# Attention's first units in the block order 0, 0, 0, 1, 0, 1, 1, 1 in place of 0, 0, 0, 0, 1, 1, 1, 1

### What is the reference?

```python
x = x + gnn0(layernorm(x), adj, ...)                     # 3327 rows of 128
x = x + ffn0(layernorm(x)[None], ...)[0]                 # the attention, below
x = x + gnn1(layernorm(x), adj, ...)
x = x + ffn1(layernorm(x)[None], ...)[0]                 # 32 experts, the best one for each row

# ffn0: 4 heads n, 4 experts e of each head, head width 32, s = t = 3327
sx = einsum('bsh,ndh->bnsd', x, hl_w) + hl_b
q = einsum('bnsd,neod->bneso', sx, wq)
k = einsum('bnsd,nod->bnso', sx, wk)
v = einsum('bnsd,nod->bnso', sx, wv)
scores = einsum('bnesd,bntd->bnest', q, k) * d ** 0.5 + causal
att = softmax(scores, axis=-1)
qkv = einsum('bnest,bntd->bnesd', att, v)
```

### Which lines change?

The fourth and the fifth unit change places: the first unit of block 1 (head 0) runs before the last unit of block 0 (head 3). All that is worked out from the list of units (tiles, groups of maxima, the schedule between them, buffers) follows it.

```diff
-    BLOCKS = (0, 0, 0, 0, 1, 1, 1, 1, 2, 2, 2, 3, 3, 3, 3, 4, 4, 4, 4, 5, 6, 5, 6, 5, 6, 5, 6, 2)
+    BLOCKS = (0, 0, 0, 1, 0, 1, 1, 1, 2, 2, 2, 3, 3, 3, 3, 4, 4, 4, 4, 5, 6, 5, 6, 5, 6, 5, 6, 2)
```

### Where does the old version spend its time?

One profiled execution on the slowest core, in us unless ns is written; L12 is line 12 of the kernel. 1 busy time (PEld: TensorE's weight loads), 2 busy tenths in 40 slices (PEclk: granted clock), 3 DMA queues, 4 the chain that ended last, 5 costly groups with the idle time before them and its releaser, 6 DMA issues. The chain is left out here.

```text
span 2258.1 us, 27669 instructions
## 1 busy us (share of the span) xinstructions
PE 2097.3 (93%) x10224; PEld 991.3 (44%) x10224; DVE 1319.9 (58%) x2473; ACT 1047.2 (46%) x2047; POOL 1244.8 (55%) x481
## 2 busy tenths in 40 slices
PE   6999678999999999999999999999986899799999
PEld 3545333444444444444444544544432343344445
DVE  4122466787777777777876776765553465512233
ACT  0212224555555555566555665656653345411222
POOL 2000023666778888889888898887644575400000
PEclk9999688999999999999999999999998899999999
DMA  7643112110000000000000000000013210044431
GB/s 294 229 181 129 44 54 62 35 39 25 20 20 20 20 19 20 20 11 7 17 13 19 11 1 20 11 19 4 20 27 144 60 29 1 1 182 177 172 130 36
DMA packets 44809, 132.41 MB, mean 59 GB/s; under 512 B 8312, under 2 KB 21784, under 8 KB 38232
## 3 DMA queue, kind: packets, MB, share of 16 engines
q1 hardware_dynamic: 44296, 130.19, 17.4%
q10 hardware_dynamic: 384, 0.52, 0.1%
HBM read 101.25 MB, written 8.98 MB: 49 GB/s over the span
## 5 line engine op out<-in xcount | busy, mean ns | idle before, releaser
L962 DVE TENSOR_REDUCE a_tops<-ap_slot 128x1 f32<-128x512 f32 (+3 forms) x1428 | 892.0, 673 | 374.8 <-PE ap_slot L1080 265.5
L888 ACT ACTIVATE a_probs<-ap_score 128x512 f32<-128x512 f32 x1404 | 774.8, 596 | 613.2 <-PE ap_score L1100 572.4
L1080 PE MATMUL ap_slot<-kst,a_qst 96*128 96x512 f32 (+3 forms) x1568 | 602.1, 409 | 51.5 <-DVE a_tops L962 25.2
L1100 PE MATMUL ap_score<-a_qst,kst 98*128 98x512 f32 x1404 | 627.4, 454 | 6.8 <-DMA a_qst<-shift_scratch 5.9
L832 POOL TENSOR_TENSOR a_pair_sum<-a_probs 128x2048 f32<-128x2048 f32 (+3 forms) x139 | 464.5, 3342 | 255.1 <-ACT a_probs L888 253.7
L837 POOL TENSOR_TENSOR a_pair_sum<-a_pair_sum,a_probs 128x2048 f32<-128x2048 f32 (+1 forms) x142 | 571.7, 4026 | 40.7 <-ACT a_probs L888 21.8
L1100 PEld LDWEIGHTS ap_score<-a_qst,kst 98*128 98x128 f32 x1404 | 267.4, 192 | 357.1 <-issue 306.3
L1114 PE MATMUL ap_o<-a_probs,vals 128*32 128x512 f32 (+3 forms) x3520 | 403.9, 532 | 3.3 <-ACT a_probs L888 2.4
L1080 PEld LDWEIGHTS ap_slot<-kst,a_qst 96*128 96x128 f32 x1568 | 303.2, 197 | 139.1 <-DVE a_tops L962 79.9
L268 PE MATMUL gp_near<-g_adj,xn 128*128 128x512 f32 (+1 forms) x364 | 157.6, 587 | 16.1 <-DVE xn L169 16.1
L1899 PE MATMUL mp_near<-moe_adj,z 128*128 128x512 f32 (+1 forms) x364 | 166.6, 571 | 0.0
(11 more groups left out here) (205 smaller groups left out, 1508.2 us busy)
## 6 DMA issues: line engine op xcount, KB each, us to landing
g_adj<-adj_main SPq DMA_DIRECT2D x12, 1792.0 KB, 6.7
moe_adj<-adj_main SPq DMA_DIRECT2D x12, 1792.0 KB, 6.8
g_adj<-adj_main SPq DMA_DIRECT2D x12, 1536.0 KB, 6.1
moe_adj<-adj_main SPq DMA_DIRECT2D x12, 1536.0 KB, 6.1
a_qst<-a_q_high SPq DMA_DIRECT2D x184, 64.0 KB, 2.0
a_qst<-a_q_low SPq DMA_DIRECT2D x96, 64.0 KB, 2.0
o_scratch<-a_o_tile SPq DMA_DIRECT2D x24, 256.0 KB, 2.4
x_o_in<-o_scratch SPq DMA_DIRECT2D x20, 256.0 KB, 5.1
```

The source lines that it names most:

```text
L888: act.activation(probs[t % PROBS][:, :, j * P:(j + 1) * P], ps_score[k % 3][:].rearrange("p (e s) -> p e s", e=NE), ACT.Exp).then_inc(prob ...
L962: dve.tensor_reduce(to, at, X, ALU.max).then_inc(slot_free, 1)
L1080: last = pe.matmul(to[:, i * keys:(i + 1) * keys], qst[u % QBUFS][0:3 * HD, e + i, j * P:(j + 1) * P], kst[0:3 * HD, n, (b if diagonal els ...
L1100: last = pe.matmul(to, kst[0:ROWS, n, key_tile * P:(key_tile + 1) * P], qst[u % QBUFS][0:ROWS, :, j * P:(j + 1) * P], start=True, stop=Tru ...
```

### How long did it take before?

| what | value |
|---|---|
| median of 3 runs | 2252.38 us (2246.8 to 2257.66) |
| profiled execution, own time | 2259.86 us |
| its span | 2258.1 us |
| mean granted TensorE clock | 0.958 |
| TensorE busy | 2097.3 us, 93% |
| VectorE busy | 1319.9 us, 58% |
| ScalarE busy | 1047.2 us, 46% |
| GpSimd busy | 1244.8 us, 55% |
| maxima on VectorE (L962) | 1428 of 673 ns |
| scores on TensorE (L1100) | 1404 of 454 ns |
| chain that ended last | TensorE, lines of the last stage |

### What did the forecast say?

TensorE was taken to bound the kernel (93% busy). Minus 8.5 us from two waits and 1.5 from the clock, plus 2 for tighter packing, gave minus 8 of 2252: 2244.5 us, range 2237 to 2253.

### Did it help?

New time over old: 0.9971, so close to no change.

The changed kernel takes 2249.14 us (2239.99 to 2252.64), the kernel before, run beside it, 2255.11 us (2246.69 to 2263.29): ratio 0.9971, 95% interval 0.9957 to 0.9985, so 6 to 6.5 us less. Timed again beside other kernels it came to 2249.54 us, ratio 0.9974 (0.9953 to 0.9996). The profiled execution has a span of 2246.2 us, against 2258.1. Of these 11.9 us, 5.7 lie ahead of attention, in code that is the same in both (the first score starts at 267.57 us, before at 273.24). So the two spans may not be compared whole.

What follows compares the result with a forecast made beforehand.

Steps and rivals of the forecast that it cites:

- no change beyond 0.5%: Whole kernel: time within 0.5% of the kernel before, chance 0.72; faster by more 0.24, slower by more 0.04.
- TensorE bounds this stretch and a wait saved reaches the end: Attention: TensorE is 93% busy and alone in the last chain, so time saved early should reach the end.
- The first wait: TensorE's 9.2 us wait for query rows ahead of unit 4's maxima: about 4.5 us hidden behind other work.
- The second wait: TensorE's 8.4 us wait for query rows ahead of unit 5's maxima: 4 us hidden behind other work.
- Other moves: Moves of query rows other than those for units 4 and 5: none comes short.
- the way to slower: Units 2 and 3: packed maxima wait for their own moves, each 5 us stall keeps half clock; 2258 us results.
- Tighter packing: First two units: 13 groups of maxima to a full-width tile in place of 9, costing plus 2 us.
- The clock: Granted clock falls to 0.50 in the two waits and recovers slowly; shorter waits give perhaps 1.5 us back.

### Why the prediction came out

The forecast was 8 us less (2244.5 us from 2252.38, range 2237 to 2253, no change beyond 0.5% the likeliest case). Measured were 6 us less, 2249.14 us against 2255.11, ratio 0.9971 (0.9957 to 0.9985). The mechanism was right for the first of the two waits and wrong for the second, and the sum came near by luck, because misses went either way.

The main cause: the order change puts other work, among it maxima of the unit of block 1 that now comes fourth, between the request for unit 4's queries (units counted from 0) and the row maxima that need them, and it moves 27 groups of maxima away from a place where VectorE couldn't keep up. The wait ahead of unit 4's maxima fell from 9.2 us to 5.7, and TensorE is idle 3.2 us less over the first sixteen units (38.9 us in both profiles of the kernel before, 35.7 and 35.6 in those of the changed one). The rest of the 6 us isn't idle time. It is put down to the clock, since the busy time for the same products fell from 617.7 us to 611.3 in one profile and 616.7 in the other; how much of that belongs to the order isn't shown.

- **TensorE bounds this stretch and a wait saved reaches the end: right as far as it can be seen.** At the queries of unit 6 the gain was 9.3 us (88.5 to 79.2), and 570 us later 9.6 (656.6 to 647.0); in the second pair of profiles 4.9 and 4.0. Behind that point two profiles of one kernel differ by up to 7 us. The medians are 6 us apart.
- **The first wait, said to lose 4.5 us behind work of the next key tile: right in kind, 3.5 in size.** It went from 9.2 to 5.7 us, and behind just the work that was forecast: three scores, four groups and an output product. The move itself took the same 10.8 us from queries to maxima. The output product was priced at 1.5 us from a row in which the clock was still rising, and took 1.07; a group was priced at VectorE's 0.67 us and took TensorE 0.4 to 0.5. (At the prediction's own prices the added work is 5.1 us here and 3.7 at the second wait, where it had 4.5 and 4; its sum hardly changes by that.) Where the block 1 unit's maxima had to be done a quarter of a tile sooner, so that this work no longer stood there, the wait was 8.96 us again, idle time 38.0 us, and the ratio 0.9981 (0.9965 to 0.9997).
- **The second wait, said to lose 4 us: wrong, it went from 8.4 to 8.65.** This is the step that failed. The prediction put unit 5's first group into the third quarter of its key tile, as a line of maxima drawn through 98 groups at 12.5 tiles would. The real line leaves (3.75 tiles, 60 groups) straight for (32, 195), 4.78 groups to a tile, so that group comes in the second quarter; it had been there before the change too, behind the same two score products. Only one group of unit 4 was added. The prediction was also wrong to say that in the kernel before unit 5's maxima begin right behind the move.
- **Other moves, said not to come short: nearly.** Unit 2's maxima now come so early that they wait 1.1 to 1.4 us for their own transfers. This was the way to slower that the prediction named; at this size it takes a fifth of the gain and doesn't turn it.
- **Tighter packing, said to cost 2 us of waits for VectorE: wrong in sign in the units concerned.** Up to the queries of unit 6 the kernel before waits 1.7 us for VectorE's reductions, since 27 groups of unit 4 are crammed between the two waits (VectorE busy 5.00 of 5 us from 330 to 335 us). In the changed kernel that cramming is gone, and these waits with it; up to 620 us later ones make up for it, 10.0 us against 9.8. With the first wait covered in the old order, so that the groups were crammed more, 3.0 us were saved on the queries and 1.1 us given back to VectorE. Idle time fell by 1.6 us only, and no gain could be measured: 0.9997 (0.9981 to 1.0013). With the crowd gone and the cover of the first wait taken away, in the changed order, it was 0.9 us less than before. So both count, the cover and the groups moved from the crowded place: 1.6 and 0.9 us by themselves, 3.2 together, by one profile each.
- **The clock, said to give 1.5 us: not steady.** The busy time of the same work was 6.4 us less in one profile and 0.9 less in the other, with equal instructions and nearly equal waits.

One part of the clock's gain was in both pairs of profiles. These stretches of the kernel before, and then of the changed one, lie around the second wait (columns: stretch, us, busy of PE, PEld, DVE, ACT, POOL, granted clock, DMA share, GB/s):

```profile
330.00:335.00 5.00, 4.25 (x24) 1.71 (x24) 5.00 (x8) 1.67 (x3) 0.61 (x1) 1.00 0.00 0
335.00:340.00 5.00, 3.96 (x7) 1.39 (x6) 4.86 (x9) 1.02 (x2) 0.00 (x0) 0.58 0.00 0
340.00:345.00 5.00, 0.00 (x0) 0.00 (x0) 0.20 (x1) 0.66 (x2) 0.00 (x0) 0.50 0.39 95
```

```profile
320.00:325.00 5.00, 5.00 (x32) 2.07 (x31) 5.00 (x9) 3.33 (x7) 0.61 (x1) 1.00 0.01 3
325.00:330.00 5.00, 0.07 (x1) 0.00 (x0) 2.84 (x5) 0.71 (x2) 0.00 (x0) 0.73 0.37 91
```

The same place in the timeline of the kernel before (start, us, engine, line, operation, idle before it):

```profile
333.99 1.69 PE L1080 MATMUL ap_slot<-kst,a_qst 96*128 96x512 f32 x3 [0.66 <-DVE a_tops L962]
336.58 2.08 PE L1067 MATMUL ap_slot<-sxT,wp_att 128*128 128x512 f32 x2 [0.90 <-DVE a_tops L962]
337.67 1.42 PE L1100 MATMUL ap_score<-a_qst,kst 98*128 98x512 f32 x1
```

In the kernel before, the granted clock fell to 0.50, its lower level of 1.2 GHz, early in the stretch with the mean of 0.58, while TensorE was still at work between short waits for VectorE (0.66 us at 333.99, 0.90 at 336.58), and it stayed there through the wait for transfers that followed. So the queries and the two scores ahead of that wait ran at half clock: the two products of the queries took 2.08 us, in the changed kernel 1.08, and from the queries' start to the wait it was 3.4 us against 2.1. The changed kernel keeps 1.00 up to its second wait. Half clock lasted 17 us there before and 10 after, in both profiles of each.

A larger difference was at the start, where the clock rose some 15 us behind the first score in both profiles of the kernel before and within 5 us in those of the changed one; in one of the latter it then fell back for 14 us. The order doesn't fix that: with both waits held back, the old order had the early rise too, and with the cover of the first wait removed the changed order had the late one. The Trainium skill, "TensorE: Matmul & The Clock Gate", section "What's actually happening", says that the window in which the chip watches TensorE's activity runs freely and isn't reset when a kernel starts, so that the moment of a clock change differs between runs of one kernel. The two profiles of the changed kernel agree so far as the clock took another course in each, with 62.35 and 66.47 us of busy time for the same products.

How much lies in such waits was shown by holding the maxima of units 4 and 5 back by 1.5 key tiles more, until their queries had nearly landed: in the changed order 0.9917 (0.9901 to 0.9933), 12 us below the changed kernel by the ratios, with 10.8 us less idle time in the first sixteen units. With the load of the next stage's weights moved later as well it was 0.9930 (0.9905 to 0.9956). In the old order the same hold gave 0.9952 (0.9933 to 0.9972) once the load of the next stage's weights no longer stood ahead of the shift rows. It gave 0.9969 (0.9954 to 0.9983) with that load in its place and unit 4's maxima allowed to end a tile later still, where new waits of 4.0 and 2.9 us for shift rows had come up.

What stays open is whether the block order is worth anything once no unit waits long for queries. The changed order was 0.9930 (0.9905 to 0.9956) and the old 0.9952 (0.9933 to 0.9972) under the same hold with the load moved, which overlap; idle time was 3.1 us less in the changed order, one profile each, with the clock rising 26 us behind the first score in one and 18 in the other.

### What carries over to other kernels?

Where work is laid out by a schedule ahead of time, the schedule has to know how long a transfer takes: here a move of queries needed 10.8 us from the product that makes them to their use (11.8 where that product ran at half clock), and the schedule asked only that it be begun first; holding its consumer back was worth about 12 us on top, twice what reordering the units gave. Count what stands between the request and its first use in the real list of steps rather than by a line drawn by hand, as one quarter of a key tile stood between a wait covered in part and one that wasn't. Idle times of single profiles repeated to 0.1 us here in both kernels that were profiled twice, and can be compared; busy times differed by 5 us in one program, so leave what rests on them to the medians.

### What did the runs show of the hardware?

- The SP queue takes 0.62 us for each of the twelve transfers of a move (4.95 us for eight, 2.49 for four), and the last has landed 2.0 us after its issue began; the serial issue, 7.4 us of the 10.8, is most of the latency. The Trainium skill, "DMA: Bandwidth & Descriptors", section "Anatomy of one DMA — SWDGE (gpsimd) path", gives about 2.0 us of fixed cost for one transfer on GpSimd's path. The landing time here, of transfers from SP, is as long, and the issues come on top.
- A wait of 1.43 us, with 3.57 us of work in its 5 us, was followed by the clock's fall from 1.00 to 0.56 and 0.50 in the stretches of 5 us behind it; in the other profile a wait of 1.09 us at the same place was not. The busy time of the first units differs by 4 us between the two.
- With the load of the next stage's weights on its way (241 GB/s moved from 285 to 290 us), the two stores of 16 shift rows each that were issued at 285.10 us in the changed kernel let the queue go on at 288.89, 3.8 us later; the next two, issued behind the load, took from 289.62 to 291.42, 1.8 us.
